# An attention stage on one Trainium2 core: mixed row tiles in each step, another order of the steps, a fourth row tile bank in place of a bank of its own for the turned maximum, and no filler matmuls

## The chip, the core and the metric

The kernel runs on one core of a Trainium2 chip. The metric is the device time of one launch, in microseconds (us). Engines are written as the profile writes them: PE is TensorE's matmuls and PEld its weight loads, DVE is VectorE, ACT is ScalarE, POOL is GpSimd and SP is SyncE, which issues most DMAs.

## What is computed

The reference is a network of two blocks on x of 4 x 1024 tokens by 256. The change touches one piece of the first block, the causal attention over 16 heads of 16 columns, cut here to what matters:

```python
a = jnp.einsum('bqhd,bkhd->bhqk', q, k) / Dh ** 0.5
a = jnp.where(mask, a, NEG_INF)          # causal, L = 1024
a = jax.nn.softmax(a, axis=-1)
o = jnp.einsum('bhqk,bkhd->bqhd', a, v)
```

After it come a mixture of experts, a linear recurrence and a gated feed-forward network, which the change leaves as they are.

## The kernel before, in words

`build_attend` computes the attention in 16 **units** of four heads each (4 sequences by 4 groups of heads, `B * QUADS`). Each unit needs two passes over its scores.

- **The row pass** finds the maximum of each score row. A row tile (`row_tile` of TensorE, L870) is a matmul of 128 queries against up to 512 keys of one head into one bank of `score`; VectorE reduces it to a column of maxima: `tensor_tensor_reduce` with the causal mask where the tile holds the diagonal (L989, written as a custom operation and a read of the accumulator), or `tensor_reduce` where it doesn't (L993). A unit has 48 tiles (`NTILE`): 12 pairs of query block and half in `HALVES`, each for four heads. Their widths are 512, 384, 256 and 128 keys; TensorE computes at least 256 columns (`NARROW`). VectorE reads only the true width.
- **The turned pass** computes the scores again with keys on the partitions and the maximum already subtracted (`scoreT`, L909), ScalarE takes the exponential into `probs` (L957), GpSimd zeroes what lies above the diagonal (L835), and `values` (L888) multiplies with v into the bank `outps`, four heads in four column groups of the array at once.

A unit has 12 **steps**, `STEPS`: two query chunks `qc` of 512, with 4 and 8 key blocks `j`. A step computes four `scoreT` tiles (one per head, in the order `TURNED_HEADS`), and beside each of them one row tile of a later unit: the program of TensorE alternates L909, L870, L909, L870, and so on. A `scoreT` matmul and the row tile behind it use different halves of the array's rows (`rows_of`: heads with even number in partitions 0 to 63, odd ones in 64 to 127). After the third pair of a step (`n == 2`) stands `values` of the step two earlier (`LAG`).

The banks set who waits: `scoreT` has three (`NTURNED`), so the `scoreT` matmul number m waits for the exponential number m - 3. `score` has three (`NSCORE`), so a row tile waits until VectorE has reduced the tile three before it. `outps` and `small` have one each: eight in all. TensorE, like the others, runs its instructions in order, so what stands behind a waiting matmul waits too.

Once per unit the maxima of the next unit are turned: VectorE splits them (`split_max`, L1005 to L1011, at the end of step 7 and in step 8), TensorE transposes them into the bank `small` in step 9 (`turn_max`, L876), ScalarE copies them (L939), and SP spreads them by four DMAs into rows of `qst`, which the next unit's first `scoreT` waits for.

In steps 0, 1, 4 and 5 (`FILLED`) TensorE runs a **filler** behind the fourth pair: a 128x128 float32 matmul of the identity into `small` (L922), whose result nobody reads.

The first unit's 48 row tiles and 16 of the second's run ahead of all units, with VectorE behind them. In the last four units GpSimd also issues 44 indirect DMAs (L815) and eight subtractions (L842), and ScalarE eight casts (L966). Unit 14 has row tiles in steps 0 to 7 only, unit 15 has none.

## Time and profile before

| | us |
|---|---|
| median of 3 runs (lowest, highest) | 1414.12 (1414.09, 1416.36) |
| the profiled execution | 1412.58 |
| its span, first to last instruction | 1410.8 |
| of it, the 16 units | 223.86 to 702 |
| mean granted TensorE clock over the span | 0.941 |

| engine | busy us | share of the span |
|---|---|---|
| PE (matmuls) | 1258.0 | 89% |
| PEld (weight loads) | 937.3 | 66% |
| DVE | 992.1 | 70% |
| ACT | 686.0 | 49% |
| POOL | 313.5 | 22% |

The busy share of PE is that of matmuls whose ends are modelled and which overlap each other; it doesn't tell how full the array is. The stage is best read from the starts of weight loads (PEld), since each matmul has one just ahead of it and a load that waits shows where TensorE's program stood still. In the timeline consecutive instructions of one line are merged: "x8" of L888 is one `values`.

### The profile page before, as it was taken

The numbers are of one execution on the slowest core, as the hardware profiler recorded it, in microseconds if no ns is written. First come the engines' busy times: TensorE is split into PE (matmuls) and PEld (weight loads), VectorE is DVE, ScalarE is ACT, GpSimd is POOL, SyncE is SP. The second block draws the span as 40 slices with busy tenths as digits, with TensorE's granted clock in tenths as the row PEclk, the third lists the DMA queues.
The fourth block names the chain that finished last, engine by engine and source line by source line (L and its number), as shares of the span: only waits on it lengthen the run. The fifth ranks groups of instructions, "written<-read, shape, count | busy, mean of one in ns | idle before, by whom it ended". The sixth has DMA issues, their size and how long they took to land. (4 is left out here: it accounts for less than half of the span.)

```text
span 1410.8 us, 23085 instructions
## 1 busy us (share of the span) xinstructions
PE 1258.0 (89%) x8139; PEld 937.3 (66%) x8139; DVE 992.1 (70%) x2494; ACT 686.0 (49%) x1430; POOL 313.5 (22%) x351
## 2 busy tenths in 40 slices
PE   6777469999999999999889999999987579999998
PEld 6666334444444444444279999999977568888886
DVE  7699768888888888884045565555663368888884
ACT  3333104777776777777444453554533423333332
POOL 0022150111111111487100000000040434444210
PEclk9999756999999999999579999999999789999999
DMA  8089793435544455411144244532431522222100
GB/s 294 16 209 228 173 202 104 64 63 88 86 74 63 75 83 91 77 51 57 30 148 147 83 161 164 172 115 80 158 131 36 152 59 61 61 64 72 46 16 31
DMA packets 100596, 144.03 MB, mean 102 GB/s; under 512 B 29748, under 2 KB 65526, under 8 KB 100480
## 3 DMA queue, kind: packets, MB, share of 16 engines
q1 hardware_dynamic: 93536, 127.98, 36.3%
q0 software_dynamic: 6144, 13.65, 3.7%
q10 hardware_dynamic: 800, 0.92, 0.5%
q8 instruction: 65, 1.06, 0.3%
q14 instruction: 51, 0.42, 0.1%
HBM read 92.68 MB, written 52.30 MB: 103 GB/s over the span
## 5 line engine op out<-in xcount | busy, mean ns | idle before, releaser
L957 ACT ACTIVATE probs<-scoreT 128x512 f32<-128x512 f32 (+3 forms) x768 | 330.3, 497 | 140.1 <-PE scoreT L909 132.3
L870 PE MATMUL score<-kst,qst 48*128 48x512 f32 (+2 forms) x768 | 274.5, 435 | 25.1 <-DMA vst<-v_rows 23.7
L989 DVE CUSTOM_DVE_ANT_0 score<-score,queue 128x256 f32<-128x256 f32 (+3 forms) x512 | 238.0, 519 | 67.5 <-PE score L870 67.3
L909 PE MATMUL scoreT<-qst,kst 50*128 50x512 f32 (+2 forms) x768 | 251.8, 416 | 20.8 <-ACT probs L957 20.6
L909 PEld LDWEIGHTS scoreT<-qst,kst 50*128 50x128 f32 x768 | 124.8, 192 | 201.4 <-ACT probs L957 174.2
L888 PE MATMUL outps<-probs,vst 128*17 128x512 f32 (+3 forms) x1536 | 169.7, 515 | 2.1 <-ACT outT L951 1.2
L870 PEld LDWEIGHTS score<-kst,qst 48*128 48x128 f32 x768 | 132.6, 195 | 50.9 <-DMA vst<-v_rows 24.2
L993 DVE TENSOR_REDUCE rowmax<-score 128x1 f32<-128x512 f32 x256 | 158.8, 683 | 9.4 <-PE score L870 7.9
L835 POOL TENSOR_SCALAR_AFFINE_SELECT probs<-probs 128x512 f32<-128x512 f32 x128 | 81.6, 637 | 356.7 <-ACT probs L957 356.6
L1382 DVE TENSOR_TENSOR hlo<-hidden,hhi 128x320 fp32r<-128x320 f32 x128 | 80.3, 627 | 76.5 <-ACT hhi L1323 76.5
L1323 ACT CAST hhi<-hidden 128x320 fp32r<-128x320 f32 x128 | 59.0, 461 | 133.9 <-DVE hidden L1378 133.9
L1378 DVE TENSOR_TENSOR hidden<-act_out,ups 128x320 f32<-128x320 f32 x128 | 62.2, 486 | 57.2 <-ACT act_out L1319 34.6
L104 PE MATMUL yps<-split,fhhi 128*128 128x256 f32 x224 | 65.1, 291 | 22.1 <-DVE fhlo L1789 19.8
L1221 POOL TENSOR_TENSOR state<-state,shares 128x1024 f32<-128x1024 f32 x8 | 19.5, 2434 | 288.2 <-DMA shares<-shares_t 288.2
L989 DVE DVE_READ_ACCUMULATOR2_ANT rowmax<- 128x1 f32 x512 | 72.2, 141 | 0.0
L1734 ACT CAST fhhi<-fhidden 128x512 fp32r<-128x512 f32 x48 | 29.8, 621 | 86.7 <-DVE fhidden L1866 86.7
L1591 POOL DMA_INDIRECT answer<-answers,index x64 | 64.4, 1007 | 23.5 <-issue 17.1
L815 POOL DMA_INDIRECT queues<-xn_all,slots x64 | 62.9, 983 | 16.1 <-issue 14.8
L105 PE MATMUL yps<-split,fhlo 128*128 128x256 f32 x224 | 64.4, 288 | 0.0
L106 PE MATMUL yps<-split,fhhi 128*128 128x256 f32 x224 | 64.3, 287 | 0.0
L104 PEld LDWEIGHTS yps<-split,fhhi 128*128 128x128 f32 x224 | 44.1, 197 | 23.4 <-DVE fhlo L1789 20.4
L1368 DVE TENSOR_TENSOR qlo<-tps,qhi 128x256 fp32r<-128x256 f32 x40 | 16.1, 416 | 61.0 <-ACT qhi L1311 61.0
(273 smaller groups left out, 3160.7 us busy)
## 6 DMA issues: line engine op xcount, KB each, us to landing
qk_parts<-parts SPq DMA_DIRECT2D x32, 512.0 KB, 3.9
qst<-qk_parts SPq DMA_DIRECT2D x96, 128.0 KB, 6.0
kst<-qk_parts SPq DMA_DIRECT2D x90, 128.0 KB, 7.0
fresh<-in_L_ffn_wg SPq DMA_DIRECT2D x8, 1024.0 KB, 7.1
fresh<-in_L_ffn_wu SPq DMA_DIRECT2D x8, 1024.0 KB, 9.0
raw<-in_L_ffn_wd SPq DMA_DIRECT2D x8, 1024.0 KB, 11.6
state<-attn_t SPq DMA_DIRECT2D x14, 512.0 KB, 4.2
queues<-zeros SPq DMA_DIRECT2D x10, 512.0 KB, 6.9
```

The costliest lines, as they stand in the source:

```text
L104: nc.tensor.matmul(out, left[0], right[0], start=first, stop=False)
L105: nc.tensor.matmul(out, left[1], right[0], start=False, stop=False)
L106: return nc.tensor.matmul(out, left[0], right[1], start=False, stop=last)
L835: nc.gpsimd.affine_select(out=tile, in_=tile, compare_op=ALU.is_ge, fill=0.0, base=0, pattern=[[0, 4], [1, P]], channel_multiplier=-1).the ...
L870: nc.tensor.matmul(bank[:, 0:wide], qst[q][part, pair, qt * P:(qt + 1) * P], kst[q][part, pair, k0:k0 + wide], start=True, stop=True).then ...
L888: mm = nc.tensor.matmul(outps[32 * h:32 * h + VW, off:BANK], vst[q][:, j, h * VW:(h + 1) * VW], probs[s % 3][:, h, off:BANK], start=j == 0 ...
L909: nc.tensor.matmul(scoreT[m % NTURNED][:, low:BANK], kst[q][part, pair, j * P:(j + 1) * P], qst[q][part, pair, qc * BANK + low:(qc + 1) * ...
L957: nc.scalar.activation(probs[s % 3][:, h, off:BANK], scoreT[m % NTURNED][:, off:BANK], ACT.Exp).then_inc(exp_done, 1)
L989: nc.vector.tensor_tensor_reduce(out=bank, in0=bank, in1=causal[:, BANK - width:BANK], scale=1.0, scalar=-3e38, op0=ALU.add, op1=ALU.max, ...
L993: nc.vector.tensor_reduce(top, bank, AX.X, ALU.max).then_inc(max_done, 1)
L1382: nc.vector.tensor_tensor(hlo[:, f, cols], hidden[n % 2][:, :], hhi[:, f, cols].bitcast(F32), ALU.subtract).then_inc(hlo_done, 1)
L1591: nc.gpsimd.indirect_dma_start(answer[k][s][:, t, :], None, g.answers, bass.IndirectOffsetOnAxis(ap=index[s][:, k, t:t + 1], axis=0)).then ...
```

## The change

- `STEP_ORDER` replaces the rising order of the key blocks: the widths of the exponentials in a unit's 12 steps, before 512, 384, 256, 128, 512 five times, 384, 256, 128, become 512, 256, 384, 128, 512, 512, 512, 384, 512, 256, 512, 128.
- `HALVES` becomes three groups of four pairs, and `TILES` deals each group's four out to four steps so that every step has one tile of each of the four, every head being paired with another one in each step. Before, the four tiles of a step were the same pair for four heads.
- `NSCORE` is 4. The bank for it is the one of `small`, which is gone.
- The maximum is turned into a bank of `scoreT`. The rotation over the three banks gets one more place per unit, behind number 37 (`TURN_AT`), so TensorE turns the maximum after the second pair of step 9 instead of the first, and ScalarE's copy frees the place. `place`, `max_place` and `free_place` work out banks and waits.
- The filler is gone, and `values` ends its accumulation at the last key block of the new order.

```diff
--- before.py
+++ after.py
@@ -619,20 +619,21 @@
 
 
 
-STEPS = [(qc, j) for qc in range(L // BANK) for j in range((qc + 1) * TPC)]
+STEP_ORDER = [(0, 2, 1, 3), (0, 1, 2, 5, 3, 6, 4, 7)]
+STEPS = [(qc, j) for qc in range(L // BANK) for j in STEP_ORDER[qc]]
 NS = len(STEPS)
 MASKED_STEPS = [s for s, (qc, j) in enumerate(STEPS) if j >= qc * TPC]
 
 
-HALVES = [(3, 0), (2, 0), (1, 0), (0, 0), (7, 1), (6, 1), (5, 1), (4, 1), (4, 0), (5, 0), (6, 0), (7, 0)]
+HALVES = [[(3, 0), (0, 0), (7, 0), (6, 1)], [(4, 0), (1, 0), (5, 0), (5, 1)], [(7, 1), (2, 0), (6, 0), (4, 1)]]
 TURNED_HEADS = (0, 2, 1, 3)
 ROW_HEADS = (1, 3, 0, 2)
-TILES = [(h, qt, half) for qt, half in HALVES for h in ROW_HEADS]
+TILES = [(h, *four[(n + turn) % 4]) for four in HALVES for turn in range(4) for n, h in enumerate(ROW_HEADS)]
 NARROW = 2 * P
 GROUP = 64
 PAIRS = 2
 NTILE = len(TILES)
-NSCORE = 3
+NSCORE = 4
 NTURNED = 3
 
 
@@ -640,6 +641,8 @@
 LAG = 2
 FIRST_TILES = 8
 TURN_MAX = 9
+TURN_AT = 4 * TURN_MAX + 1
+ITEMS = 4 * NS + 1
 COPY_OUT = {TPC + LAG: 0, LAG: 1}
 KEEP_OUT = {TPC + LAG + 1: 0, LAG + 1: 1}
 LOAD_NEXT = LAG
@@ -662,7 +665,6 @@
 PIECES = [(m, n) for m in range(2) for n in range(WCOLS // BANK)]
 PIECE_AT = [TAIL + 1 + 2 * n for n in range(len(PIECES))]
 EARLY = 20
-FILLED = (0, 1, 4, 5)
 KEPT = 16 * 2 * 4
 
 
@@ -694,8 +696,6 @@
         score = [psum(f"score{n}", [P, BANK]) for n in range(NSCORE)]
         scoreT = [psum(f"scoreT{n}", [P, BANK]) for n in range(NTURNED)]
         outps = psum("outps", [P, BANK])
-        small = psum("small", [P, P])
-        turned_max = small[0:MAXROWS * 4 * QT, :]
 
         sent = ctx.enter_context(nc.semaphore("sent"))
         tally = sem("a_tally")
@@ -726,6 +726,26 @@
         ones_in = sem("ones_in")
         LOADS = 2 * 2 * len(TERMS) + 1
         MAXSTEPS = 3
+
+        def place(u, m):
+
+            return scoreT[(u * ITEMS + m + (m > TURN_AT)) % NTURNED]
+
+        def max_place(u):
+
+            return scoreT[((u - 1) * ITEMS + TURN_AT + 1) % NTURNED if u else NTURNED - 1][0:MAXROWS * 4 * QT, 0:P]
+
+        def free_place(pe, item):
+
+            u, m = item // ITEMS, item % ITEMS
+            if item == -1:
+                pe.wait_ge(max_copied, PRIME + 1)
+            elif item >= 0 and m == TURN_AT + 1 and u == B * QUADS - 1:
+                free_place(pe, item - NTURNED)
+            elif item >= 0 and m == TURN_AT + 1:
+                pe.wait_ge(max_copied, PRIME + u + 2)
+            elif item >= 0:
+                pe.wait_ge(exp_done, PRIME + u * 4 * NS + m - (m > TURN_AT) + 1)
 
         def rows_of(h, count):
 
@@ -872,8 +892,9 @@
 
                 def turn_max(u):
                     pe.wait_ge(max_step, PRIME + (u + 1) * MAXSTEPS)
-                    pe.wait_ge(max_copied, PRIME + u)
-                    nc.tensor.transpose(turned_max, maxparts[:, :, :, :].rearrange("p r h t -> p (r h t)").bitcast(F32),
+                    if u:
+                        free_place(pe, (u - 1) * ITEMS + TURN_AT + 1 - NTURNED)
+                    nc.tensor.transpose(max_place(u), maxparts[:, :, :, :].rearrange("p r h t -> p (r h t)").bitcast(F32),
                                         g.ident[:, :]).then_inc(max_turned, 1)
 
                 def values(u, q, s):
@@ -887,7 +908,7 @@
                     for h in range(4):
                         mm = nc.tensor.matmul(outps[32 * h:32 * h + VW, off:BANK], vst[q][:, j, h * VW:(h + 1) * VW],
                                               probs[s % 3][:, h, off:BANK], start=j == 0,
-                                              stop=j == (qc + 1) * TPC - 1)
+                                              stop=j == STEP_ORDER[qc][-1])
                     mm.then_inc(pv_done, 1)
 
                 def slot(i, k):
@@ -903,23 +924,20 @@
                     for n, h in enumerate(TURNED_HEADS):
                         m = 4 * s + n
                         if exists(i, unit):
-                            pe.wait_ge(exp_done, PRIME + u * 4 * NS + m - NTURNED + 1)
+                            free_place(pe, u * ITEMS + m + (m > TURN_AT) - NTURNED)
                             low = min(off, BANK - NARROW)
                             part, pair = rows_of(h, STACK + MAXROWS)
-                            nc.tensor.matmul(scoreT[m % NTURNED][:, low:BANK], kst[q][part, pair, j * P:(j + 1) * P],
+                            nc.tensor.matmul(place(u, m)[:, low:BANK], kst[q][part, pair, j * P:(j + 1) * P],
                                              qst[q][part, pair, qc * BANK + low:(qc + 1) * BANK],
                                              start=True, stop=True).then_inc(scoreT_done, 1)
                         if tiles:
                             row_tile(i + ahead // QUADS, i * QUADS + ahead, ahead % QUADS, tiles.pop(0))
-                        if s == TURN_MAX and n == 0 and exists(i, unit + 1):
+                        if m == TURN_AT and exists(i, unit + 1):
                             turn_max(u + 1)
                         if n == 2 and s >= LAG and exists(i, unit):
                             values(u, q, s - LAG)
                         if n == 2 and s < LAG and exists(i, unit - 1):
                             values(u - 1, (unit - 1) % QUADS, NS + s - LAG)
-                    if s in FILLED and exists(i, unit):
-                        pe.wait_ge(max_copied, PRIME + u + 1)
-                        nc.tensor.matmul(small[:, :], g.ident[:, :], g.ident[:, :], start=True, stop=True)
                     assert not tiles
 
                 for t in range(NTILE):
@@ -936,7 +954,7 @@
             def _(act):
                 def copy_max(u):
                     act.wait_ge(max_turned, PRIME + u + 1)
-                    nc.scalar.copy(maxturned[:, :], turned_max).then_inc(max_copied, 1)
+                    nc.scalar.copy(maxturned[:, :], max_place(u)).then_inc(max_copied, 1)
 
                 def slot(i, k):
                     unit, s = k // NS, k % NS
@@ -954,9 +972,9 @@
                         for n, h in enumerate(TURNED_HEADS):
                             m = 4 * s + n
                             act.wait_ge(scoreT_done, PRIME + u * 4 * NS + m + 1)
-                            nc.scalar.activation(probs[s % 3][:, h, off:BANK], scoreT[m % NTURNED][:, off:BANK],
+                            nc.scalar.activation(probs[s % 3][:, h, off:BANK], place(u, m)[:, off:BANK],
                                                  ACT.Exp).then_inc(exp_done, 1)
-                            if s == TURN_MAX and n == 1 and exists(i, unit + 1):
+                            if m == TURN_AT and exists(i, unit + 1):
                                 act.wait_ge(max_in[unit % QUADS], PRIME + 32 * MAXROWS * (row + 1))
                                 copy_max(u + 1)
                     if isinstance(i, int) and i == B - 1 and k in PIECE_AT:
```

How TensorE's program changes at the two places of which the prediction speaks. Both pieces are from the second unit on; the digit behind a name is its bank. First the end of step 0 and step 1 of a unit, **before**:

```order
L909 MATMUL scoreT2<-qst2,kst2 128x512 [waits exp_done]
L870 MATMUL score0<-kst3,qst3 128x512 [waits max_done]
L888 MATMUL outps<-probs1,vst1 17x256 [waits mask_done,exp_done]
L888 MATMUL outps<-probs1,vst1 17x256 x3
L909 MATMUL scoreT0<-qst2,kst2 128x512 [waits exp_done]
L870 MATMUL score1<-kst3,qst3 128x512 [waits max_done]
L922 MATMUL small<-ident 128x128 [waits max_copied]
L909 MATMUL scoreT1<-qst2,kst2 128x384 [waits exp_done]
L870 MATMUL score2<-kst3,qst3 128x384 [waits max_done]
L909 MATMUL scoreT2<-qst2,kst2 128x384 [waits exp_done]
L870 MATMUL score0<-kst3,qst3 128x384 [waits max_done]
L909 MATMUL scoreT0<-qst2,kst2 128x384 [waits exp_done]
L870 MATMUL score1<-kst3,qst3 128x384 [waits max_done]
```

and **now**, from the second pair of step 0 to `values` of step 1:

```order
L930 MATMUL scoreT1<-qst2,kst2 128x512 [waits exp_done]
L890 MATMUL score2<-kst3,qst3 128x512 [waits max_done]
L909 MATMUL outps<-probs1,vst1 17x512 [waits mask_done,exp_done]
L909 MATMUL outps<-probs1,vst1 17x512 x3
L930 MATMUL scoreT2<-qst2,kst2 128x512 [waits exp_done]
L890 MATMUL score3<-kst3,qst3 128x256 [waits max_done]
L930 MATMUL scoreT0<-qst2,kst2 128x256 [waits exp_done]
L890 MATMUL score0<-kst3,qst3 128x256 [waits max_done]
L930 MATMUL scoreT1<-qst2,kst2 128x256 [waits exp_done]
L890 MATMUL score1<-kst3,qst3 128x512 [waits max_done]
L930 MATMUL scoreT2<-qst2,kst2 128x256 [waits exp_done]
L890 MATMUL score2<-kst3,qst3 128x256 [waits max_done]
```

The filler between the steps is gone, the row tiles of one step have unlike widths, and they rotate over four banks. The `scoreT` tiles keep three.

The other place is step 9, where the maximum is turned, from its first pair on. **Before**, up to `values`:

```order
L909 MATMUL scoreT0<-qst1,kst1 128x384 [waits exp_done]
L870 MATMUL score1<-kst3,qst3 128x384 [waits max_done]
L876 MATMUL small<-ident,maxparts 64x128 [waits max_copied,max_step]
L909 MATMUL scoreT1<-qst1,kst1 128x384 [waits exp_done]
L870 MATMUL score2<-kst3,qst3 128x384 [waits max_done]
L909 MATMUL scoreT2<-qst1,kst1 128x384 [waits exp_done]
L870 MATMUL score0<-kst3,qst3 128x384 [waits max_done]
L888 MATMUL outps<-probs1,vst1 17x512 [waits exp_done]
```

and **now**, from the first pair of step 9 to the first matmul of step 10:

```order
L930 MATMUL scoreT1<-qst1,kst1 128x256 [waits exp_done]
L890 MATMUL score0<-kst3,qst3 128x256 [waits max_done]
L930 MATMUL scoreT2<-qst1,kst1 128x256 [waits exp_done]
L890 MATMUL score1<-kst3,qst3 128x512 [waits max_done]
L897 MATMUL scoreT0<-ident,maxparts 64x128 [waits exp_done,max_step]
L930 MATMUL scoreT1<-qst1,kst1 128x256 [waits exp_done]
L890 MATMUL score2<-kst3,qst3 128x384 [waits max_done]
L909 MATMUL outps<-probs1,vst1 17x384 [waits mask_done,exp_done]
L909 MATMUL outps<-probs1,vst1 17x384 x3
L930 MATMUL scoreT2<-qst1,kst1 128x256 [waits exp_done]
L890 MATMUL score3<-kst3,qst3 128x512 [waits max_done]
L930 MATMUL scoreT0<-qst1,kst1 128x512 [waits max_copied]
```

The turn has moved behind the second pair and uses a bank of the rotation: it waits for an exponential (`exp_done`), and the first `scoreT` of step 10 waits for ScalarE's copy (`max_copied`).

## Rows read from the trace of the kernel before

**Rows 1.** Windows, units 12 to 14: length, busy time of each engine, granted clock.
```profile
core 0: us, PE busy (x) PEld busy (x) DVE busy (x) ACT busy (x) POOL busy (x), PEclk, DMA share, GB/s
...
573.85:603.50 29.65, 28.22 (x205) 13.04 (x203) 25.64 (x86) 23.27 (x55) 16.88 (x20) 1.00 0.56 97
603.50:633.41 29.91, 27.20 (x201) 12.18 (x199) 24.98 (x84) 23.18 (x56) 26.20 (x28) 1.00 0.17 52
633.41:661.49 28.08, 26.45 (x185) 11.47 (x183) 18.00 (x53) 21.25 (x51) 19.67 (x23) 1.00 0.18 56
```

**Rows 2.** Windows: unit 8, then the last unit before and after the clock fell.
```profile
457.85:486.86 29.01, 27.77 (x203) 12.77 (x201) 25.25 (x86) 21.36 (x52) 5.08 (x8) 1.00 0.50 75
661.49:666.30 4.81, 4.61 (x34) 2.42 (x37) 0.00 (x0) 4.47 (x12) 4.16 (x6) 1.00 0.12 39
666.30:702.00 35.70, 33.45 (x137) 10.20 (x137) 0.00 (x0) 17.04 (x41) 7.76 (x11) 0.50 0.12 36
```

**Rows 3.** Weight loads, steps 7 and 8 of unit 8: start, duration, line, [idle before].
```profile
475.96 0.18 PEld L909 LDWEIGHTS scoreT<-qst,kst 50*128 50x128 f32 x1 [0.85 <-ACT probs L957]
...
477.15 0.18 PEld L909 LDWEIGHTS scoreT<-qst,kst 50*128 50x128 f32 x1 [0.61 <-ACT probs L957]
477.28 0.18 PEld L870 LDWEIGHTS score<-kst,qst 48*128 48x128 f32 x1
477.70 0.13 PEld L888 LDWEIGHTS outps<-probs,vst 128*17 128x17 f32 x8 [0.25 <-ACT probs L957]
478.69 0.18 PEld L909 LDWEIGHTS scoreT<-qst,kst 50*128 50x128 f32 x1 [0.85 <-ACT probs L957]
478.69 0.18 PEld L870 LDWEIGHTS score<-kst,qst 48*128 48x128 f32 x1
```

**Rows 4.** Weight loads, steps 10 and 11 of unit 8.
```profile
484.05 0.18 PEld L909 LDWEIGHTS scoreT<-qst,kst 50*128 50x128 f32 x1 [0.85 <-ACT probs L957]
...
484.91 0.18 PEld L909 LDWEIGHTS scoreT<-qst,kst 50*128 50x128 f32 x1 [0.44 <-ACT probs L957]
485.06 0.18 PEld L870 LDWEIGHTS score<-kst,qst 48*128 48x128 f32 x1
485.37 0.13 PEld L888 LDWEIGHTS outps<-probs,vst 128*17 128x17 f32 x8
```

**Rows 5.** Weight loads, steps 0 and 1 of unit 8.
```profile
457.88 0.18 PEld L909 LDWEIGHTS scoreT<-qst,kst 50*128 50x128 f32 x1 [0.33 <-ACT probs L957]
458.00 0.18 PEld L870 LDWEIGHTS score<-kst,qst 48*128 48x128 f32 x1
...
459.41 0.30 PEld L922 LDWEIGHTS small<-ident 128*128 128x128 f32 x2 [0.24 <-issue]
...
460.17 0.18 PEld L909 LDWEIGHTS scoreT<-qst,kst 50*128 50x128 f32 x1
460.59 0.18 PEld L870 LDWEIGHTS score<-kst,qst 48*128 48x128 f32 x1 [0.24 <-DVE rowmax L989]
460.96 0.13 PEld L888 LDWEIGHTS outps<-probs,vst 128*17 128x17 f32 x8 [0.18 <-ACT probs L957]
461.30 0.18 PEld L909 LDWEIGHTS scoreT<-qst,kst 50*128 50x128 f32 x1 [0.21 <-ACT probs L957]
```

**Rows 6.** Weight loads, last scoreT of step 5 and third of step 6, unit 8.
```profile
470.02 0.18 PEld L909 LDWEIGHTS scoreT<-qst,kst 50*128 50x128 f32 x1 [0.21 <-ACT probs L957]
...
471.44 0.18 PEld L909 LDWEIGHTS scoreT<-qst,kst 50*128 50x128 f32 x1
```

**Rows 7.** Weight loads, the turn in step 9 of unit 8.
```profile
479.30 0.11 PEld L876 LDWEIGHTS small<-ident,maxparts 128*64 128x64 f32 x1 [0.27 <-issue]
479.53 0.18 PEld L909 LDWEIGHTS scoreT<-qst,kst 50*128 50x128 f32 x1
```

**Rows 8.** VectorE timeline, steps 0 and 1 of unit 8.
```profile
459.75 0.73 DVE L989 CUSTOM_DVE_ANT_0 score<-score,queue 128x512 f32<-128x512 f32 x1
460.40 0.14 DVE L989 DVE_READ_ACCUMULATOR2_ANT rowmax<- 128x1 f32 x1
```

## The prediction

> **What bounds the kernel now.** The windows come first. The change touches only the 16 units, and 11 of them (1 to 11) lie between the starts 254.86 and 573.85, so 29.0 us each; unit 8 is one of them [rows 2]. In it no engine is full: VectorE is busy 25.25 us, ScalarE 21.36, GpSimd 5.08, and TensorE at full clock (granted clock 1.00) 27.77 by matmuls that overlap. So the unit is a chain through several engines, and the timeline of the weight loads shows which.
>
> Name the four `scoreT` tiles of a step T0 to T3 and the row tile behind each R0 to R3. One turn of the chain, step 7 to 8, reads so [rows 3]: T3 is loaded at 475.96 and frees its bank only when its exponential is done, so T2 of the next step, three tiles on, is loaded at 477.15 (**a** = 1.19 us). Behind T2 stands R2, loaded 0.13 late at 477.28, and behind that `values`, which starts at 477.70 (**b** = 0.55 from T2). T3 is loaded at 478.69 (**c** = 0.99 for `values`). All twelve steps are such turns, with a = 0.86 and b = 0.46 in a narrow one [rows 4]. Over unit 8 the three stretches sum to a = 12.6, b = 7.2, c = 9.2 us: the 29.0.
>
> b holds a wait that belongs to another chain. R2 should be loaded with T2, as R3 is with T3 (both at 478.69 [rows 3]). It comes later by 0.12, 0.42, 0.33, 0.14, 0.12, 0.18, 0.39, 0.13, 0.13, 0.33, 0.17 and 0.15 us in the twelve steps (first pair at 457.88 and 458.00 [rows 5], last at 484.91 and 485.06 [rows 4]): **2.6 us per unit**. The cause is shown where it is largest: VectorE's tile of 459.75 gives up the engine at 460.40, its accumulator is read for 0.14, to 460.54 [rows 8], and R2 is loaded at 460.59 [rows 5]. With three `score` banks R2 waits for the R3 before it, which was loaded only after `values`, and in steps 0, 5, 6 and 9 VectorE is also behind, since a step of four 512-wide tiles takes it 4 x 0.65 = 2.6 us (459.75 to 460.40 each).
>
> **The change part by part.**
>
> *Fourth `score` bank and mixed tiles* go together. R2 now waits for the R2 of the step before, which is loaded at least 1.8 us ahead of it (shortest step: 1.19 + 0.31 + 0.34, with a from rows 3, b from rows 4 without the lag and c = 461.30 - 460.96 [rows 5]). Every step brings VectorE one tile of each of four widths, about 2.1 us (25.25 / 12), and of the 1.8 us R2's own matmul (about the 0.42 that `values` waits for one) and reduction (0.65 + 0.14 [rows 8]) need 1.2, which leaves VectorE 0.6 to be behind. I take the lag from 2.6 to 0.3; its bounds are 0 and, if VectorE stays the one to wait for, the 2.6 of today.
>
> *Widths that no longer match.* T2 may stand beside a wider R2, and `values` waits for both. Without its lag b is 0.42 for 512 columns (477.28 to 477.70 [rows 3]) and 0.31 for 256 (485.06 to 485.37 [rows 4]). Before, the sum is 6 x 0.42 + 2 x 0.37 + 4 x 0.31 = 4.5; now seven steps have a 512 in the third pair, two 384 and three 256: 4.6. Plus 0.1. The 0.37 is halfway between.
>
> *Order of the steps.* a depends on the width of T3's exponential, c on that of the `values` two steps later. Both see the same widths in another order, so neither sum moves: 0. GpSimd's masks still have two steps, and take it 5.08 us per unit. The last key block of each chunk keeps its place.
>
> *Filler.* It stands between R3 and T0. In most steps a runs over it, since T2 waits for an exponential anyhow. Only between steps 5 and 6 does T2 come 1.42 after T3 (470.02 to 471.44 [rows 6]) against 1.19. Minus 0.24 per unit. Bounds: 0, if ScalarE's copy of `outps` is the reason there, and 4 x 0.42, the stretch of one filler (459.41 to the next load), if all were on the path; the other three are covered by the exponential.
>
> *The filler and the clock.* Over unit 8, with filler and with waits of up to 0.85 us between the weight loads, the granted clock was 1.00 [rows 2, 3]. The Trainium skill, "TensorE: Matmul & The Clock Gate", section "A second HAM failure mode: psum-queue depth-cycling", says of a kernel that rotates over PSUM banks and idles briefly between groups of matmuls that its clock kept falling back and rising. By that the filler would be what holds the clock, and the sum would end at the slower rival's 1431. The rows speak for the other: useful matmuls get denser when the unit shortens, and unit 14 ran its steps 8 to 11 with neither filler nor row tiles at 1.00 (633.41 to 661.49 [rows 1]). The sum takes no loss.
>
> *Turn in the rotation.* The turn now waits for the exponential that T2 of step 9 waited for, and T2 stands behind it. Today turn to next load is 0.23 (479.30 to 479.53 [rows 7]) and is covered by a. Now it follows it: plus 0.23 per unit, between 0 and 0.5 (if ScalarE's copy, too, comes late). The copy and SP's four DMAs behind it start later by about one pair of tiles; what waits for them is the next unit's first `scoreT`, two and a half steps on, some 5 us: 0, and if the DMAs took longer than that each unit would pay the excess.
>
> *Ahead of the units* VectorE sets the pace over 64 tiles whose sum is the same: 0.
>
> **The sum.** Per unit: -2.3 - 0.24 + 0.1 + 0.23 = -2.2, so 29.0 becomes 26.8. VectorE's 25.25 still fits in.
> - Units 0 to 11: 12 x 2.2 = 26.4.
> - Unit 13 [rows 1]: GpSimd is busy 26.20 of 29.91 us with 28 instructions, and issues DMAs between them; its masks come late there and `values` waits for them. I take 0.3. Unit 12 has this only in its second half: 1.2.
> - Unit 14: row tiles in steps 0 to 7, whose lags sum to 1.8, less GpSimd's backlog: 1.5.
> - Unit 15 has no row tiles. TensorE's clock fell at 666.30, 4.8 us into it, and it ran the other 35.7 us at 0.50 (1.2 GHz), full of matmuls (33.45 busy) [rows 2]. The filler goes from two slow steps (about 1 us); the clock may fall a little earlier (as much back): 0.
>
> Together 29.4. Against the profiled execution's 1412.58 (1.5 below the median of the runs, 1414.12) that is **1383**.
>
> **The rivals.**
> 1. *VectorE becomes the bound.* At 26.8 it would be 94% busy, each tile's reduction is followed at 0.05 by whoever waits, and the splitting of the maximum falls in steps 7 and 8. For it: 25.25 of 26.8. Against: steps now ask evenly of it. If the unit stops at 27.8, gain 12 x 1.2 + 2 = 16: 1396.
> 2. *The clock falls (slower).* Place: the steps whose `values` is 128 or 256 wide (1, 3, 11), where TensorE has least to do and two of the fillers stood. Price: in unit 15 the step at half clock took 3.5 us on average (35.7 us for 10 steps) against 2.3 in unit 14 (28.08 / 12), so 1.2 us per step. It decides from 2.2 / 1.2, about two slow steps per unit, on. With three of them: 13 x (3.6 - 2.2) = 18, so 1431. For it: the clock did fall in unit 15 as soon as the row tiles were gone, filler or not. Against: unit 14's last steps.
> 3. *The change doesn't do what it says:* the lag of R2 is TensorE's own (its sequencer needs 0.13 for the next load after a wait), and VectorE only seems to end it. Then only the filler's 0.24 and the turn's 0.23 remain: 1412, the same. Against: R3, loaded after `values`, has no such lag, and the 0.42 in step 1 ends with VectorE's row. Partly true it would leave 12 x 0.13 = 1.6 us per unit and a gain of 0.8 x 13 = 10: 1402.
>
> **How the numbers follow.** Forecast (unit of 26.3 to 27.3) 62%, own range 1376 to 1391. VectorE 16% (1391 to 1399). Lag TensorE's in part 8% (1399 to 1407), wholly 6% (1407 to 1416). Clock 6%, other losses 2%. The range, 1375 to 1402, takes in the forecast, VectorE and the middle of the third case, and leaves out some 18%. A measurement of this kernel can tell 0.2%, 2.8 us. Faster 0.86 (the first three cases), same 0.06, slower 0.08 (clock and other losses).
>
> **What would show it.** In the changed kernel's weight loads R2 stands within 0.05 us of T2 in most steps; a stays 1.19 in wide and 0.86 in narrow steps, 1.42 in step 9 and 1.19 from 5 to 6; `values` to T3 stays 0.99; units start 26.8 apart; the granted clock is 1.00 over all of unit 8. Wrong would be: R2 late still (VectorE, if its row ends just before), a granted clock under 1.00 in a middle unit, T1 or T0 of step 10 waiting for the copy, or a longer a because a wide row tile holds the rows that the next T needs.

## The result and the profile after

The changed kernel takes 1405.17 us (median; 1392.65 to 1432.62) against 1412.3 for the kernel before, measured beside it: a ratio of **0.9937 [0.9909, 0.9964]**. It is faster by 0.6%, where 2.1% was predicted, and outside the range. The ratio is that of the mean times without slow runs, which here are the three of the changed kernel's twenty that lie over 1.5% above its fastest, so it isn't the quotient of the two medians. The profiled execution took 1399.74 us, with a span of 1398.0 and a mean granted clock of 0.920.

First the middle of the kernel. Windows of the kernel after, columns as in [rows 1]: unit 8, which answers to [rows 2].

```profile
446.30:473.14 26.84, 25.00 (x196) 10.27 (x195) 25.06 (x84) 21.43 (x52) 5.09 (x8) 1.00 0.51 82
```

26.84 us in place of 29.0, and all of units 1 to 5 and 7 to 11 take 26.84 to 26.86. The weight loads of the kernel after in unit 8, for the two steps of which the prediction spoke, show why (they answer to [rows 5] and [rows 3, 7]).

```profile
447.63 0.18 PEld L930 LDWEIGHTS scoreT<-qst,kst 50*128 50x128 f32 x1 [0.85 <-ACT probs L975]
...
448.81 0.18 PEld L930 LDWEIGHTS scoreT<-qst,kst 50*128 50x128 f32 x1 [0.66 <-ACT probs L975]
448.81 0.18 PEld L890 LDWEIGHTS score<-kst,qst 48*128 48x128 f32 x1
449.12 0.13 PEld L909 LDWEIGHTS outps<-probs,vst 128*17 128x17 f32 x8
449.46 0.18 PEld L930 LDWEIGHTS scoreT<-qst,kst 50*128 50x128 f32 x1 [0.21 <-ACT probs L975]
...
450.32 0.18 PEld L930 LDWEIGHTS scoreT<-qst,kst 50*128 50x128 f32 x1 [0.32 <-ACT probs L975]
...
465.37 0.18 PEld L930 LDWEIGHTS scoreT<-qst,kst 50*128 50x128 f32 x1 [0.85 <-ACT probs L975]
...
466.61 0.11 PEld L897 LDWEIGHTS scoreT<-ident,maxparts 128*64 128x64 f32 x1 [0.69 <-issue]
466.84 0.18 PEld L930 LDWEIGHTS scoreT<-qst,kst 50*128 50x128 f32 x1
466.84 0.18 PEld L890 LDWEIGHTS score<-kst,qst 48*128 48x128 f32 x1
467.21 0.13 PEld L909 LDWEIGHTS outps<-probs,vst 128*17 128x17 f32 x8 [0.18 <-ACT probs L975]
```

R2 stands at 448.81, with its T2, where [rows 5] had it 0.42 later. T3 to T2 is 1.18 (447.63 to 448.81); in step 9 it is 1.47 (465.37 to 466.84), with the turn 0.23 ahead of T2. Over the unit a sums to 12.64, R2's lag to 0.04, the rest of b to 4.87 and c to 9.29.

Then the ends. The line of the granted clock in 40 slices, of the kernel before and of the one after:

```profile
PEclk9999756999999999999579999999999789999999
```

```profile
PEclk9999855999999999876589999999998799999999
```

Each slice is 35 us. From the seventeenth on, the end of the units, the second line has lower digits in five slices where the first has them in two. Windows of the kernel before for its first and last unit, then of the kernel after for units 0, 12 to 15, and between them unit 6 cut where its clock fell and rose.

```profile
223.86:254.86 31.00, 29.95 (x188) 13.96 (x185) 25.43 (x84) 20.91 (x50) 4.44 (x7) 0.86 0.08 26
661.49:700.81 39.32, 37.14 (x155) 12.45 (x158) 0.00 (x0) 21.51 (x51) 11.28 (x15) 0.56 0.13 37
```

```profile
224.12:255.84 31.72, 30.66 (x181) 13.01 (x179) 24.99 (x83) 21.03 (x51) 4.45 (x7) 0.70 0.10 35
390.10:403.30 13.20, 12.36 (x103) 5.25 (x106) 12.96 (x41) 11.27 (x27) 3.18 (x5) 1.00 0.70 103
403.30:410.10 6.80, 6.75 (x30) 2.35 (x29) 3.27 (x14) 3.50 (x8) 0.00 (x0) 0.50 0.61 118
553.70:585.17 31.47, 29.52 (x196) 11.57 (x195) 25.44 (x84) 23.37 (x56) 16.74 (x19) 0.84 0.51 91
585.17:619.78 34.61, 31.70 (x195) 12.43 (x193) 26.78 (x84) 23.64 (x56) 27.14 (x30) 0.75 0.15 47
619.78:648.68 28.90, 26.15 (x176) 9.81 (x175) 17.54 (x56) 21.32 (x51) 19.23 (x24) 0.89 0.18 53
648.68:688.91 40.23, 36.34 (x147) 11.19 (x150) 0.00 (x0) 21.42 (x51) 10.81 (x14) 0.50 0.13 37
```

Before, the clock was 1.00 from 232.8 to 666.3 without a break. After, it rises at 242.9, falls in unit 6 for 6.8 us, in unit 12 for 10.2, in unit 13 for 17.1, and at 642.2, two steps ahead of unit 15, for the rest of the units. In the 6.80 us at 0.50 TensorE is busy for 6.75: at half clock the same matmuls just take longer. So where a unit gained 2.15 us at full clock, six units (0, 6, 12 to 15) gave much of it back.

### The profile page after: what moved, and what is told of

It reads as the page before. It is cut to its first block and busy times, and to the rows that moved or that the text cites. A ratio compares the mean times of both kernels' runs of the same rounds, so it can differ in the third digit from the quotient of the medians.

```text
span 1398.0 us, 22827 instructions
## 1 busy us (share of the span) xinstructions
PE 1235.2 (88%) x8011; PEld 905.6 (65%) x8011; DVE 989.3 (71%) x2494; ACT 687.6 (49%) x1430; POOL 314.1 (22%) x351
## 5 line engine op out<-in xcount | busy, mean ns | idle before, releaser
L890 PE MATMUL score<-kst,qst 48*128 48x512 f32 (+2 forms) x768 | 268.3, 440 | 25.7 <-DMA vst<-v_rows 24.0
L930 PEld LDWEIGHTS scoreT<-qst,kst 50*128 50x128 f32 x768 | 134.7, 202 | 234.9 <-ACT probs L975 210.8
L930 PE MATMUL scoreT<-qst,kst 50*128 50x512 f32 (+2 forms) x768 | 258.6, 439 | 23.8 <-ACT probs L975 20.9
L1007 DVE CUSTOM_DVE_ANT_0 score<-score,queue 128x128 f32<-128x128 f32 (+3 forms) x512 | 241.3, 508 | 45.8 <-PE score L890 44.0
L1011 DVE TENSOR_REDUCE rowmax<-score 128x1 f32<-128x512 f32 x256 | 172.7, 685 | 18.5 <-PE score L890 17.1
L909 PE MATMUL outps<-probs,vst 128*17 128x512 f32 (+3 forms) x1536 | 181.4, 548 | 4.1 <-POOL probs L855 1.5
L890 PEld LDWEIGHTS score<-kst,qst 48*128 48x128 f32 x768 | 136.4, 202 | 38.8 <-DMA vst<-v_rows 24.5
L1609 POOL DMA_INDIRECT answer<-answers,index x64 | 65.0, 1016 | 23.5 <-issue 17.1
L909 PEld LDWEIGHTS outps<-probs,vst 128*17 128x17 f32 x1536 | 27.1, 97 | 50.5 <-issue 26.8
```

Source lines behind the costliest of these rows:

```text
L890: nc.tensor.matmul(bank[:, 0:wide], qst[q][part, pair, qt * P:(qt + 1) * P], kst[q][part, pair, k0:k0 + wide], start=True, stop=True).then ...
L909: mm = nc.tensor.matmul(outps[32 * h:32 * h + VW, off:BANK], vst[q][:, j, h * VW:(h + 1) * VW], probs[s % 3][:, h, off:BANK], start=j == 0 ...
L930: nc.tensor.matmul(place(u, m)[:, low:BANK], kst[q][part, pair, j * P:(j + 1) * P], qst[q][part, pair, qc * BANK + low:(qc + 1) * BANK], s ...
L1007: nc.vector.tensor_tensor_reduce(out=bank, in0=bank, in1=causal[:, BANK - width:BANK], scale=1.0, scalar=-3e38, op0=ALU.add, op1=ALU.max, ...
L1011: nc.vector.tensor_reduce(top, bank, AX.X, ALU.max).then_inc(max_done, 1)
L1609: nc.gpsimd.indirect_dma_start(answer[k][s][:, t, :], None, g.answers, bass.IndirectOffsetOnAxis(ap=index[s][:, k, t:t + 1], axis=0)).then ...
```

## The experiments

Each was run beside the kernel before. "Median" is the median time in us, "unit 8" and "unit 15" are the lengths of those units in the profiled execution, from the first exponential of one unit to that of the next; the clock was 1.00 over unit 8 in all but experiment 2. Two theories stood against each other: **F**, the filler held the clock, and its removal costs the missing 20 us; **M**, shorter and denser units hold it by themselves, and something else is missing.

| | median | ratio [95%] | unit 8 | unit 15 |
|---|---|---|---|---|
| before | 1412.30 | | 29.01 | 39.3 |
| after | 1405.17 | 0.9937 [0.9909, 0.9964] | 26.84 | 40.2 |
| 1 after + 4 fillers | 1406.02 | 0.9936 [0.9904, 0.9967] | 27.48 | 41.7 |
| 2 before, no filler | 1467.69 | 1.0399 [1.0349, 1.0448] | (clock low) | 40.0 |
| 3 before + 4th bank | 1395.58 | 0.9887 [0.9841, 0.9933] | 27.55 | 35.4 |
| 4 after + fillers in the wait | 1425.68 | 1.0055 [1.0015, 1.0095] | 29.42 | 28.0 |
| 5 after + 2 fillers | 1389.91 | 0.9856 [0.9818, 0.9894] | 27.07 | 33.8 |
| 6 as 5, unit 14, 15 padded | 1385.46 | 0.9796 [0.9763, 0.9828] | 27.10 | 27.4 |
| 7 after, old step order, 4 fillers | 1394.99 | 0.9879 [0.9846, 0.9912] | 27.61 | 39.6 |
| 8 before + mixed tiles | 1418.10 | 1.0031 [0.9996, 1.0066] | 29.15 | 35.0 |
| 9 as 6, 4 fillers in the last four units | 1383.61 | 0.9780 [0.9738, 0.9822] | 27.06 | 27.9 |
| 10 as 9, prologue padded | 1379.11 | 0.9778 [0.9733, 0.9824] | 27.09 | 27.9 |
| 11 as 3, no filler | 1404.31 | 0.9933 [0.9902, 0.9965] | 27.01 | 40.4 |
| 12 as 3, unit 14, 15 padded | 1389.21 | 0.9828 [0.9794, 0.9863] | 27.74 (its neighbours 27.5) | 27.8 |

**1. Fillers back.** The filler writes the `scoreT` bank that the next step's first tile takes, so it waits for the same exponential.

```diff
+FILLED = (0, 1, 4, 5)
+                    if s in FILLED and exists(i, unit):
+                        m = 4 * (s + 1)
+                        free_place(pe, u * ITEMS + m + (m > TURN_AT) - NTURNED)
+                        nc.tensor.matmul(place(u, m)[:, 0:P], g.ident[:, :], g.ident[:, :], start=True, stop=True)
```

> The changed kernel with the four fillers back behind steps 0, 1, 4 and 5, now into the bank that the next scoreT tile overwrites. Theory A (the gain was lost to TensorE's clock, which falls without the filler): the granted clock is 1.00 in all middle units, the clock falls only in unit 15, units stay 26.85 to 27.1 us apart, and the kernel comes to 1380 to 1388 us, some 20 us under the changed kernel. Rival B (the clock falls because the stage is shorter and denser in waits, filler or not): granted clock under 1.00 in units 12 and 13 as in the changed kernel, 1398 to 1410 us.

**2. The filler taken from the kernel before.** `FILLED = ()`, nothing else.

> The kernel before with nothing but its four fillers taken away. Theory A: the clock falls in middle units here too, above all in units 12 and 13, and in unit 0 it rises later; the time is 1412 to 1430 us, so no faster although it does less. Rival B (the filler holds nothing): granted clock 1.00 from 233 to 666 us, the 0.24 us per unit of the filler is saved, 1406 to 1410 us.

For the kernel before this one decides for F: it is 4.0% slower, and with 1467.69 us far over what even theory A had expected. Two windows of it, units 3 and 4.

```profile
318.19:353.61 35.42, 34.63 (x195) 14.52 (x193) 25.42 (x86) 21.26 (x52) 5.08 (x8) 0.71 0.41 62
353.61:382.42 28.81, 27.39 (x195) 12.48 (x193) 25.08 (x86) 21.24 (x51) 5.07 (x8) 1.00 0.48 77
```

The same work takes 28.81 us at full clock, 0.2 less than with filler, and 35.42 where the clock falls within it, which it did in most units of this run. In the kernel before the filler's own cost is 0.2 us per unit, and the clock it holds is worth over 50 us per run.

Experiment 1 came out otherwise than I had expected: as long as the kernel after. Windows of it, units 8, 13 and 15.

```profile
453.50:480.98 27.48, 26.21 (x204) 11.31 (x203) 25.29 (x84) 21.70 (x52) 5.07 (x8) 1.00 0.53 80
591.77:621.15 29.38, 26.15 (x203) 11.25 (x201) 25.45 (x84) 23.54 (x57) 26.23 (x29) 1.00 0.17 51
650.78:692.49 41.71, 39.09 (x155) 13.24 (x158) 0.00 (x0) 21.71 (x51) 10.83 (x14) 0.50 0.12 35
```

The clock does hold, without a break from 248.4 to 644.4: unit 13 takes 29.38 for 34.61. But every unit pays 0.64 for it (27.48 less 26.84), where four fillers had cost 0.2 before; experiment 5 tells behind which steps. Against the profile of the kernel after, units 6, 12 and 13 are shorter by 1.8 + 3.2 + 5.2 = 10.2 us; ten units pay 0.65 each, 6.5; unit 0, where the clock rose later, is 3.6 longer, units 14 and 15 together 2.2, and what lies outside the units 5.9. That compares one execution with one. So for the changed kernel F is borne out by the clock of the middle units and not by the time.

**3. The fourth bank alone**, with the old tiles, the old order of the steps and the four fillers of experiment 1.

```diff
-STEP_ORDER = [(0, 2, 1, 3), (0, 1, 2, 5, 3, 6, 4, 7)]
+STEP_ORDER = [(0, 1, 2, 3), (0, 1, 2, 3, 4, 5, 6, 7)]
-HALVES = [[(3, 0), (0, 0), (7, 0), (6, 1)], ...
+HALVES = [(3, 0), (2, 0), (1, 0), (0, 0), (7, 1), ...
```

> Old order of steps, old row tiles, but four score banks, the turned maximum in a scoreT bank, and the fillers. It asks how much of the unit's 2.15 us is the bank's alone. Theory A1 (the bank does it): R2 within 0.05 us of T2 in all but the wide steps, units 27.0 to 27.4 us, clock 1.00, 1384 to 1392 us. Rival A2 (the mixed tiles are needed: VectorE is still behind after steps of four 512-wide tiles): R2 0.2 to 0.4 late in steps 1, 6 and 9, units 27.8 to 28.4, 1394 to 1402 us.

Its unit 8 is 27.55 us, 1.5 less than that of the kernel before with the same fillers. Step 2 still has R2 0.19 behind T2. The time, 1395.58, lies between the two theories.

**4. Filler inside the wait.** Eleven fillers per unit stand behind the second pair of a step, ahead of T2, in R2's bank, where TensorE waits anyway.

```diff
+                        if n == 1 and s in FILLED and exists(i, unit):
...
+                            nc.tensor.matmul(bank[:, 0:P], g.ident[:, :], g.ident[:, :], start=True, stop=True)
```

> The changed kernel with eleven fillers per unit (all steps but 9), each ahead of the third scoreT tile, where TensorE waits for an exponential anyway, into the bank of the row tile behind it. Theory A: clock 1.00 in all middle units and a later fall in the last two, units 26.9 to 27.3, 1376 to 1386 us. Rival C (a filler there is not hidden, as it takes 0.42 and the wait is 0.3 to 0.6): units up to 28.5 us, 1395 to 1405 us with the clock full.

Weight loads of experiment 4 in a wide step: T3, the filler, and T2 of the next step.

```profile
482.67 0.18 PEld L931 LDWEIGHTS scoreT<-qst,kst 50*128 50x128 f32 x1 [0.64 <-ACT probs L981]
...
483.50 0.30 PEld L942 LDWEIGHTS score<-ident 128*128 128x128 f32 x2 [0.31 <-issue]
483.92 0.18 PEld L931 LDWEIGHTS scoreT<-qst,kst 50*128 50x128 f32 x1
```

T3 to T2 is 1.25, not 1.19, and in the narrow steps, where 0.86 was needed, up to 1.33; over the unit a is 15.5 in place of 12.64. The wait of 0.85 is not free time: 0.31 pass without a load ahead of the full-array filler (my reading is that the tiles ahead of it drain, which no run here isolates), and it takes 0.42 more. Unit 8 went to 29.42 and the kernel to 1425.68, longer than even the rival had it. What it shows all the same: with this filler the clock held until 712, and unit 15 took 28.0 us for 40.2.

**5. Fillers behind steps 1 and 5 only**, `FILLED = (1, 5)`, where I took experiment 1 to have had them at no cost.

> The changed kernel with fillers behind steps 1 and 5 only, the two whose values is 128 wide. In the run with four fillers those behind steps 0 and 4 cost 0.2 and 0.4 us per unit and these two nothing. Theory (these are the places where the clock is lost, and they are free): units 26.8 to 27.0 us apart, granted clock 1.00 in all middle units, 1390 to 1398 us. Rival (the clock is held by the sum of all matmuls over a unit, not by these steps): the clock still falls in units 12 and 13, 1398 to 1406 us.

Its unit 8 is 27.07, 0.23 over the kernel after, so the reading on which this experiment was built was wrong. Measured from the first exponential of one step to that of the next, step 0 of experiment 1 is 0.3 longer than in the kernel after, but its step 1 is 0.28 shorter than that of experiment 5, so that delay was no cost of the unit. The weight loads of step 1 (here of unit 9) show the cost: T3, the filler, and T2 of step 2.

```profile
470.06 0.18 PEld L931 LDWEIGHTS scoreT<-qst,kst 50*128 50x128 f32 x1 [0.21 <-ACT probs L980]
...
470.50 0.30 PEld L945 LDWEIGHTS scoreT<-ident 128*128 128x128 f32 x2 [0.24 <-ACT probs L980]
...
471.26 0.18 PEld L931 LDWEIGHTS scoreT<-qst,kst 50*128 50x128 f32 x1
```

T3 to T2 is 1.20 here and 0.86 in the kernel after (449.46 to 450.32); 0.1 of it comes back in step 2. Behind step 5, where T3 to T2 is 1.19 anyhow, this experiment's filler costs nothing. In experiment 1 the one behind step 0, with 1.18 there without it, costs nothing either, and the one behind step 4 adds 0.41 in step 5, where a filler stands as well (27.48 less 27.07).

The clock of experiment 5 held from 229.4 to 581, through units 1 to 12, and fell in unit 13 all the same. That window of it:

```profile
575.96:614.85 38.89, 37.02 (x198) 15.31 (x197) 27.47 (x84) 23.56 (x56) 27.39 (x30) 0.65 0.14 42
```

**6. The last units padded.** In place of each row tile that units 14 and 15 lack stands a 512-wide matmul nobody reads.

```diff
+                        if not exists(i, unit + tiles_beside(s)[0]) and exists(i, unit):
+                            part, pair = rows_of(ROW_HEADS[n], STACK)
+                            pe.wait_ge(max_done, PRIME + B * QUADS * NTILE - 3 + n)
+                            nc.tensor.matmul(score[n][:, :], qst[q][part, pair, 0:P], kst[q][part, pair, 0:BANK], start=True, stop=True)
```

> As e5_fill15, and in the last two units, where row tiles are missing, a 512 wide matmul of the same form in the place of each, whose result nobody reads. Theory (the clock falls in units 14 and 15 because the row tiles are gone): it stays 1.00 to the end of unit 15, units 14 and 15 take 27 us each instead of 29 and 40, and the kernel comes to 1374 to 1386 us. Rival (the last units are slow for another reason, such as GpSimd's masks behind its DMAs): units 14 and 15 over 32 us with the clock full.

Windows of experiment 6, units 14 and 15:

```profile
619.38:646.66 27.28, 25.68 (x200) 10.63 (x199) 17.80 (x56) 21.50 (x51) 18.98 (x23) 1.00 0.19 56
646.66:674.07 27.41, 25.93 (x198) 10.25 (x200) 0.00 (x0) 21.30 (x50) 11.13 (x15) 1.00 0.18 54
```

With 48 matmuls more that nobody reads, unit 15 is done in 27.41 us where it took 40.23 and, in the kernel before, 39.32. The prediction took the half clock there as given. Against experiment 5, whose unit 15 took 33.8 and whose median is 1389.91, the whole gained 4.5 us, and the two intervals overlap a little. In units 12 and 13 the clock fell in this run too (30.4 and 32.0 us).

**7 and 8. Order and tiles apart.** Experiment 7 is the kernel after with only `STEP_ORDER` of before and four fillers. Experiment 8 is the kernel before with only the new `HALVES` and `TILES`: three banks, mixed widths.

> Mixed row tiles, four score banks and the four fillers, with the old order of the steps. Theory (the order moves nothing, and only decides where fillers cost): units 27.0 to 27.5 us, clock 1.00 in the middle units, 1386 to 1396 us. Rival (the order itself is worth over 0.5 us per unit): units 28 us or more.

Unit 8 of experiment 7 is 27.61, 0.13 over that of experiment 1: the order is worth little.

> The kernel before with nothing but the mixed row tiles: three score banks, old order, fillers. Theory (the bank is what frees R2, tiles of one width only make it worse): R2 still 0.1 to 0.5 us behind T2 in most steps, units 28.2 to 28.8 us, 1402 to 1410 us. Rival (mixing alone frees it, the fourth bank is idle): R2 within 0.05 us, units 27.5 us or less, 1390 to 1398 us.

Weight loads of experiment 8, step 0 of unit 8, T2 and R2:

```profile
469.51 0.18 PEld L909 LDWEIGHTS scoreT<-qst,kst 50*128 50x128 f32 x1 [0.22 <-ACT probs L957]
470.04 0.18 PEld L870 LDWEIGHTS score<-kst,qst 48*128 48x128 f32 x1 [0.35 <-DVE rowmax L993]
```

With three banks and mixed tiles R2 is late by 0.53 here and by 2.1 in the unit, against 2.6 unmixed. The unit is no shorter for it (29.15 us), since T2 to `values` without the lag takes 4.9 in place of 4.5 and T3 to T2 0.2 more, and the time is that of the kernel before, above what I had expected.

**9, 10. More cover.** 9 puts the two other fillers back in units 12 to 15 alone; 10 adds a matmul nobody reads behind each of the last 24 row tiles of the prologue's first unit and the first 10 of its second.

```diff
+                    if s in ((0, 1, 4, 5) if i == B - 1 else FILLED) and exists(i, unit):
...
+                    if t >= NTILE // 2:
+                        spare(0, t)
```

> As e6_tail, with the four fillers (behind steps 0, 1, 4 and 5) in the last four units, where GpSimd's masks hold TensorE up, and two elsewhere. In the runs with two fillers the clock fell in units 12 and 13, in those with four it did not. Theory (TensorE idles longest there, so it needs more to hold the clock): granted clock 1.00 from the rise in unit 0 to the end of unit 15, units 12 and 13 at 28.3 and 29.4 us, 1376 to 1384 us. Rival (chance decides where the clock falls): it falls there as before, 1382 to 1390 us.

> As e9_last4, and from the middle of the first unit's row tiles on each row tile is followed by a matmul of the same form in the other half of the rows, whose result nobody reads, while VectorE sets the pace. Theory (the clock rises late in unit 0 because TensorE has little to do before it): it rises before 224 us, unit 0 takes 27 to 28 us instead of 29 to 35, 1371 to 1380 us. Rival (such narrow work doesn't raise it, or slows the row tiles): unit 0 starts later or the clock rises at 230 to 250 as before, 1378 to 1386 us.

Windows of experiment 9, unit 13, and of experiment 10, units 0, 13 and 15:

```profile
581.69:615.65 33.96, 30.72 (x203) 12.96 (x201) 26.94 (x84) 23.73 (x56) 27.16 (x30) 0.85 0.15 47
```

```profile
222.79:251.40 28.61, 27.37 (x185) 11.94 (x183) 24.92 (x83) 20.91 (x51) 4.44 (x7) 0.86 0.12 42
577.56:606.94 29.38, 26.15 (x203) 11.25 (x201) 25.45 (x84) 23.53 (x57) 26.21 (x29) 1.00 0.16 50
634.69:662.57 27.88, 26.71 (x202) 10.85 (x204) 0.00 (x0) 21.48 (x50) 11.15 (x15) 1.00 0.19 53
```

In the profiled execution of 9 the clock fell in unit 13 with all four fillers there, and so it did in that of 12 (unit 13 took 33.92), so they don't hold it surely; GpSimd is busy there in 26 to 27 of the unit's microseconds, and TensorE waits for its masks. The profile of 10 is what the kernel looks like with the clock held throughout. The medians of 9 and 10 (1383.61 and 1379.11) are not told apart, nor is it shown that the padding of the prologue is why the clock rose at 230.8 (in experiment 5, without it, it rose at 229.4). Both are 2.2% below the kernel before, the best versions found.

**11, 12. The fourth bank, without filler, and with the padding.** 11 is experiment 3 with `FILLED = ()`; 12 is experiment 3 with the padding of 6.

> Old order of steps and old row tiles with four score banks, and no filler: the changed kernel less its order and its mixed tiles. Theory (order and mixed tiles are worth nothing per unit, but they spread TensorE's work so that the clock mostly holds without filler): the clock falls in many middle units, as in the kernel before without filler, 1430 to 1460 us. Rival (the bank alone, by shortening the waits, holds it as well): few falls, 1395 to 1410 us.

> As e3_banks_fill (old order, old row tiles, four banks, four fillers), with matmuls in the place of the missing row tiles of the last two units. Theory (the tail is worth the same here): unit 15 takes 28 us instead of 35 to 40, 8 to 12 us under e3_banks_fill, 1382 to 1390 us, and 12 x 0.45 = 5 us over the version with two fillers and the new order. Rival (the order matters more): over 1392 us.

11 takes the time of the kernel after with none of its order and tiles. It differs from experiment 2 by the fourth bank and the place of the turn, and is 63 us faster: at full clock a unit takes 27.01 us instead of 28.81, some 29 us over 16 units, and I put the rest down to the clock falling less often. So M has its part too: the shorter unit alone holds the clock in most units, though not in all.

12 takes 1389.21, 6.4 under experiment 3, and the two intervals overlap. Experiment 11's units 2 and 8 (its profiled execution was the longest of its runs, so it shows more of the fall than most):

```profile
288.16:322.20 34.04, 32.80 (x195) 12.63 (x193) 25.33 (x86) 21.34 (x52) 5.09 (x8) 0.70 0.41 65
459.95:486.96 27.01, 25.09 (x195) 10.20 (x193) 24.73 (x86) 21.18 (x51) 5.09 (x8) 1.00 0.54 81
```

Its weight loads of T2 and R2 in step 2 of unit 8:

```profile
463.88 0.18 PEld L930 LDWEIGHTS scoreT<-qst,kst 50*128 50x128 f32 x1
464.24 0.18 PEld L890 LDWEIGHTS score<-kst,qst 48*128 48x128 f32 x1 [0.17 <-DVE rowmax L1007]
```

With four banks and unmixed tiles R2 still waits for VectorE here, by 0.36, and in step 6 by 0.15: 0.5 per unit.

## Why the prediction was wrong

**The step that failed** is "The filler and the clock", which ended "The sum takes no loss". It read a clock of 1.00 over unit 8 with four fillers in it, and held that shorter units would keep it without. Experiment 2 shows that in the kernel before the filler was what held it. In the changed kernel, without it, the clock fell in units 6, 12, 13 and 14, which cost some 18 us with the ends (below). I had set "denser" against "no filler" with one row on the second: unit 14's steps 8 to 11 had neither filler nor row tiles at 1.00, but they were 4 steps, and 4.8 us later the clock fell. "Denser" was not wholly wrong: without filler the kernel with four banks takes 1404.31 (11) and the one with three 1467.69 (2). What the Trainium skill reports ("TensorE: Matmul & The Clock Gate", "A second HAM failure mode: psum-queue depth-cycling") was thus right in kind: experiment 2 is such a kernel, with 35.42 us at a clock of 0.71. In size, the slower rival (three slow steps in each unit, 1431) overstated it for the change, and its chance of 6% looks too small: the clock fell in some units and not in most. That fillers would have kept the loss away from the changed kernel is shown in part: with two of them (5) the ratio is 0.9856 against 0.9937, 11 us less, and the intervals don't touch; with four (1) the middle units keep their clock and the time is the same.

**What it cost**, from the profiled execution of the kernel after, each unit against what it takes at full clock. Unit 0: 31.72 against 31.0 - 2.2, 2.9. Unit 6: 29.34 against 26.85, 2.5. Unit 12: 31.47 against 27.6 (28.27 in experiment 1 less its 0.64), 3.9. Unit 13: 34.61 against 28.7 (29.38 less 0.64; an estimate, and up to 0.4 too low, since in this unit of experiment 1 T3 to T2 is 1.20 behind step 5 and not 1.47), 5.9. Unit 14: 28.90 against the sum's 26.6, 2.3. Unit 15: 0.9 over the 39.32 of before. Together 18.4. The span fell by 12.8; 12.8 + 18.4 = 31.2, and the sum had said 29.4. The other 5 us, between the profiled 1399.74 and the median, stay open. The mean clock of the runs doesn't settle them: one of 1401.58 us has 0.897, one of 1405.33 has 0.917. Part of the mean is no time at all, as the same stretch ahead of the attention shows in the kernel after and in experiment 11:

```profile
19.50:70.70 51.20, 41.01 (x182) 39.27 (x182) 38.92 (x132) 19.56 (x26) 2.52 (x3) 1.00 0.32 125
```

```profile
19.50:70.70 51.20, 40.95 (x184) 39.01 (x181) 38.77 (x131) 19.34 (x26) 3.28 (x3) 0.50 0.32 125
```

The same work is done there at either clock; over a whole run such a stretch lowers the mean by 0.018.

Point by point:

- **R2's lag**: right in kind, 2.6 became 0.04 (0.3 predicted). The bank takes it to 0.5 (11) and the mixed tiles take the rest; the tiles alone take it to 2.1 (8). In time per unit the bank is nearly all of it. With the lag falls the first rival, for unit 8 stood at 26.84 with VectorE 93% busy, and the third, by which the lag was TensorE's own.
- **Widths that no longer match**: +0.1 predicted, 4.87 against 4.54 (b less the lag, in unit 8 of each), so +0.3. Steps 2 and 6 take 0.54 from T2 to `values`, since `values` waits there for the copy of `outps`.
- **Order of the steps**: a and c as predicted (12.64 for 12.6, 9.29 for 9.2). The whole of order and tiles is worth 0.17 us per unit (27.01 in experiment 11, 26.84), the bank with the moved turn 1.8 (28.81 in experiment 2, 27.01).
- **Filler on the path**: 0.24 predicted; experiment 2 measured 0.2.
- **Turn**: +0.23 to 1.42 from T3 to T2 in step 9 predicted, +0.28 to 1.47 measured. The copy and its DMAs held nobody up.
- **Per unit**: 26.8 predicted, 26.85 measured. The errors in lag and widths cancelled, which was luck.
- **Units 12 and 13**: at full clock 27.6 and 28.7, a gain of 2.0 and about 1.2 where 1.2 and 0.3 stood. GpSimd limits them less than I took.
- **Unit 15**: 0 predicted, +0.9 measured, of the same cause: the clock fell at 642.2, already in unit 14, not 4.8 us into unit 15.
- **Unit 0**: a full 2.2 was counted. The clock, which rises within this unit, rose at 242.9 in place of 232.8, and the unit came out 0.7 longer than before.

**Still open.** What decides when the clock rises in unit 0: in fourteen profiled executions it came between 229.4 and 260.5, in kernels with the same prologue too (248.4 and 229.4 in experiments 1 and 5), and unit 0 took 28.6 to 41.1 us with it, which is more than most of the differences between the kernels. And what makes it fall in one unit and not in its twin: steps 0 to 5 of unit 6 in the kernel after are the same as those of unit 8, to 0.01 us each, and only in unit 6 did it fall. With one profile for each kernel, no count of such falls per run can be given, only mean clocks.

## What to carry to other kernels

A matmul that nobody reads may be what holds the clock of a stage whose matmuls are cut up by short waits: before it goes, run the kernel without it and nothing else changed, since a profile at full clock doesn't tell whether it would stay so. A filler is free only where the next load waits for something else anyhow for as long as the filler's stretch takes (here 1.2 us from T3 to T2: free behind step 0 and, by itself, behind step 5; 0.2 per unit behind step 1, where only 0.86 was needed; 0.4 for one behind step 4 with another behind 5; and more inside the wait), so it must be placed anew when the stage changes. A bank used once per unit is worth more in the rotation that is waited for: with the moved turn it gave 1.8 us per unit, while order and widths gave 0.2; and where the last stage runs at half clock for want of work, work added can shorten it (40.2 to 27.4 us).

## What the runs showed of the hardware

- The clock fell where TensorE was busy by the profile for 12.36 of the 13.20 us before it (unit 6), with waits of at most 0.85 us between loads, and in units of the same shape it did not. Once low, it stayed low through unit 15 with TensorE busy for 36.34 of 40.23 us, on 50 rows or 17 columns of the array at a time. Busy time in the profile doesn't tell when it rises either: in unit 6 it rose after 6.8 us at 0.50, 6.75 of them busy, and in unit 0 of experiment 8 only after 35.9 us that were busy throughout.

```profile
224.56:260.50 35.94, 35.94 (x154) 15.72 (x154) 21.11 (x68) 18.65 (x41) 3.19 (x5) 0.50 0.05 16
```

- In unit 15 a 512-wide matmul on 48 rows beside each `scoreT` tile was enough to keep it at 1.00, in all four profiles that had it (6, 9, 10, 12).
- A full-array matmul behind a pair in separate row halves was loaded after 0.31 us without a load (experiment 4; 0.24 before the filler in [rows 5]), whereas two matmuls in different halves were loaded in the same instant (448.81 and 448.81).
